# Routing weights applied to the expert rows where they are made, and attention's gathers adding straight into h

### What is the reference?

```python
h = tok(x, value)                                   # embedding and value terms, layer-normed, (32, 500, 128)
h = h + mingru(layernorm(h))
h = h + moe(layernorm(h))
h = h + cross_attention(layernorm(h))               # 8 heads of 16, keys and values of the other half of the batch
h = h + layernorm(h)                                # what the last block comes to in this kernel

def moe(x):                                         # E = 64 experts, K = 2, CAP = 256, D = 128, H = 64
    xf = x.reshape(-1, d)
    scores = sigmoid(xf @ gate_w.T)
    top_scores, top_idx = top_k(scores, K)
    top_scores = top_scores / (top_scores.sum(-1, keepdims=True) + 1e-20) * 2.5
    flat_e = top_idx.reshape(-1)
    pos = ...                                       # running count of each expert's pairs
    buf = zeros((E, CAP, d)).at[flat_e, pos].set(repeat(xf, K), mode='drop')
    h = silu(einsum('ecd,edh->ech', buf, w1)) * einsum('ecd,edh->ech', buf, w3)
    y = einsum('ech,ehd->ecd', h, w2)
    valid = (pos < CAP)[:, None]
    y_pairs = where(valid, y[flat_e, minimum(pos, CAP - 1)], 0.0)
    routed = (y_pairs.reshape(-1, K, d) * top_scores[..., None]).sum(axis=1)
    shared = silu(xf @ sw1) * (xf @ sw3) @ sw2
    return (shared + routed).reshape(bs, slen, d)
```

### Which lines change?

The rows of `x_rows` become 132 elements long: behind the 128 features stand the token's two raw scores and its two expert numbers. `front` writes these into the same tile and stores the row one iteration later. In `experts` a new function `shares` on VectorE works out, from each gathered row, the share of the expert that made it (seven operations on 128 x 4 elements in a step), and ScalarE applies it as the scale of the copy out of PSUM, which becomes four activations of 128 columns in place of one copy of 512. In `attention` the gathers carry an addition and write into h itself: a sequence's four first rows in one iteration, its four second rows in the next, once the first have landed. The scaling and both additions on VectorE and GpSimd go. GpSimd's order becomes: four gathers (second rows), split of q, four gathers (first rows), split of k; in the first four iterations both splits come ahead of all gathers. The setup of `attention` loses the work on shares and the clearing of `y_pairs`; the clearing of v moves from GpSimd to VectorE, and the waits for the DMA of ones move behind it.

```diff
@@ -18,6 +18,7 @@
...
 H, DH = 8, 16
+ROW = D + 4
 EPS = 1e-5
...
@@ -108,12 +109,11 @@
...
             "w_t": sb("w_t", [128, 6, 128]),
-            "top_scores": sb("top_scores", [T, NT, 2]),
-            "slots": sb("slots", [T, NT, 2]),
+            "slots": sb("slots", [T, NT, 2], I32),
             "who": sb("who", [128, E * 2], I32),
...
         dram = {
-            "x_rows": nc.dram_tensor("x_rows", (B * L, D), F32, kind="Internal").ap(),
+            "x_rows": nc.dram_tensor("x_rows", (B * L, ROW), F32, kind="Internal").ap(),
             "y_slots": nc.dram_tensor("y_slots", (SLOTS, D), F32, kind="Internal").ap(),
...
@@ -242,10 +242,12 @@
...
             def body(it):
-                if s := it(6):
-                    sp.wait_ge(x3_ready, s.b + 1)
+                if s := it(7):
+                    sp.wait_ge(masked, s.b + 1)
+                    sp.wait_ge(scores_set, s.b + 1)
                     sp.dma_start(dram["x_rows"][s.b * L:(s.b + 1) * L, :].rearrange("(c p) d -> p c d", c=C),
                                  x3[:, s.q4, :, :]).then_inc(rows_stored[s.q4], 16)
+                if s := it(6):
                     sp.wait_ge(x3t_copied, s.b + 1)
...
@@ -324,8 +326,7 @@
...
                 act.wait_ge(top_ready, s.b + 1)
-                act.activation(keep["top_scores"][:, bass.ds(s.tile(), C), :], top8[:, s.q2, :, 0:2],
-                               ACT.Sigmoid)
+                act.activation(x3[:, s.q4, :, D:D + 2], top8[:, s.q2, :, 0:2], ACT.Sigmoid).then_inc(scores_set, 1)
...
@@ -584,7 +585,7 @@
...
                 dve.wait_ge(dve_done, found)
-                return n.done(dve.tensor_copy(expert[:, s.q2, :, :], top_i[:, s.tile():s.tile() + C, 0:2]))
+                return n.done(dve.tensor_copy(x3[:, s.q4, :, D + 2:], top_i[:, s.tile():s.tile() + C, 0:2]))
...
@@ -593,9 +594,8 @@
...
                 lit = n.done(dve.tensor_tensor(
-                    hot[:, s.q2, :, :, :].rearrange("p c k e -> p (c k) e"),
-                    bc(expert_no[:, :], 1, 2 * C, [T, 2 * C, E]),
-                    bc(expert[:, s.q2, :, :].rearrange("p c k -> p (c k)"), 2, E, [T, 2 * C, E]), ALU.is_equal))
+                    hot[:, s.q2, :, :, :], expert_no[:, :].unsqueeze(1).unsqueeze(2).to_broadcast([T, C, 2, E]),
+                    bc(x3[:, s.q4, :, D + 2:], 3, E, [T, C, 2, E]), ALU.is_equal))
                 dve.wait_ge(dve_done, lit)
...
@@ -673,7 +673,9 @@
...
             dve.wait_ge(dve_done, both)
-            dve.tensor_tensor(keep["slots"][:, :, :], slot_0[:, :, :], late[:, :, :], ALU.add)
+            known = n.done(dve.tensor_tensor(slot_0[:, :, :], slot_0[:, :, :], late[:, :, :], ALU.add))
+            dve.wait_ge(dve_done, known)
+            dve.tensor_copy(keep["slots"][:, :, :], slot_0[:, :, :])
             dve.wait_ge(who_ready, 1)
...
@@ -862,7 +864,11 @@
...
         xt = sb("xt", [D, 4, L])
-        xs = sb("xs", [128, 4, 4, D])
+        xs = sb("xs", [128, 4, 4, ROW])
+        own = sb("own", [128, E, 2])
+        first = sb("first", [128, 2, 4])
+        total = sb("total", [128, 2, 4])
+        share = sb("share", [128, 2, 4])
         xst = sb("xst", [D, 2, 4 * 128])
...
@@ -927,6 +933,7 @@
...
                     pool.wait_ge(slots_turned, s.b - 3)
+                    pool.wait_ge(shares_ready, s.b - 3)
                 for u in range(4):
...
@@ -1020,13 +1030,37 @@
...
                         act.wait_ge(y_stored[s.q2], s.b2 * 16)
-                    act.copy(y[:, s.q2, :, :].rearrange("p (e u) d -> p e (u d)", e=2),
-                             y_ps[:, :, :2 * D]).then_inc(y_copied, 1)
+                    act.wait_ge(shares_ready, s.b + 1)
+                    for u in range(4):
+                        last = act.activation(y[:, s.q2, u, :], y_ps[:, u // 2, u % 2 * D:(u % 2 + 1) * D], ACT.Copy,
+                                              scale=share[:, s.q2, u:u + 1])
+                    last.then_inc(y_copied, 1)
...
         def _(dve):
+            n = Count(share_step)
+            dve.wait_ge(own_set, 1)
+
+            def shares(s):
+                dve.wait_ge(x_there[s.q4], s.b4 * 64 + 64)
+                if s.after(2):
+                    dve.wait_ge(y_copied, s.b - 1)
+                a, b = xs[:, s.q4, :, D], xs[:, s.q4, :, D + 1]
+                mine = own[:, 2 * s.b:2 * s.b + 2, :].rearrange("p e u -> p (e u)")
+                n.done(dve.tensor_tensor(first[:, 0, :], xs[:, s.q4, :, D + 2], mine, ALU.is_equal))
+                n.done(dve.tensor_tensor(first[:, 1, :], a, b, ALU.subtract))
+                both = n.done(dve.scalar_tensor_tensor(out=total[:, 0, :], in0=a, scalar=1e-20, in1=b, op0=ALU.add, op1=ALU.add))
+                dve.wait_ge(share_step, both)
+                n.done(dve.reciprocal(total[:, 1, :], total[:, 0, :]))
+                chosen = n.done(dve.tensor_tensor(first[:, 0, :], first[:, 0, :], first[:, 1, :], ALU.mult))
+                dve.wait_ge(share_step, chosen)
+                score = n.done(dve.tensor_tensor(first[:, 1, :], first[:, 0, :], b, ALU.add))
+                dve.wait_ge(share_step, score)
+                dve.scalar_tensor_tensor(out=share[:, s.q2, :], in0=first[:, 1, :], scalar=2.5, in1=total[:, 1, :],
+                                         op0=ALU.mult, op1=ALU.mult).then_inc(shares_ready, 1)
+
             def body(it):
...
@@ -1041,6 +1075,7 @@
...
                     dve.tensor_tensor(e_hid[:, s.q2, :], e_hid[:, s.q2, :], hid_ps[:, CAP:], ALU.mult).then_inc(e_hid_ready, 1)
+                    shares(s)
                 if s := it(4):
...
@@ -1128,23 +1160,20 @@
...
-        vec_from, pool_from = Count(vec_done), 3
+        vec_from, pool_from = Count(vec_done), 1
...
                 pool.memset(minus_half[:, :], -0.5).then_inc(pool_done, 1)
-                pool.memset(y[:, :, :, :], 0.0).then_inc(pool_done, 1)
-                pool.memset(v[:, :, :, :, :], 1.0).then_inc(pool_done, 1)
-                pool.wait_ge(pool_done, 3)
+                pool.wait_ge(pool_done, 1)
...
                              bc(one_row[:, :], 1, 4 * H, [SROW - NROW, 4 * H, L])).then_inc(ones_there, 16)
-                sp.wait_ge(ones_there, 16)
...
@@ -1181,17 +1200,22 @@
...
-            def gather(s, first, past):
-                if first == 0:
-                    if s.after(2):
-                        pool.wait_ge(combined, s.b - 1)
-                        pool.wait_ge(y_there[s.q2], s.b2 * 128)
-                for j in range(first, past):
+            def add_pairs(s, k, there):
+                if s.after(2):
+                    pool.wait_ge(there[s.q2], s.b2 * 64)
+                for c in range(C):
                     pool.indirect_dma_start(
-                        out=y[:, s.q2, j, :], out_offset=None, in_=dram["y_slots"],
-                        in_offset=bass.IndirectOffsetOnAxis(ap=slots_i[:, tile(s) + j // 2, j % 2:j % 2 + 1], axis=0),
-                        bounds_check=SLOTS - 1, oob_is_err=False,
-                    ).then_inc(y_there[s.q2], 16)
+                        out=h[:, tile(s) + c, :], out_offset=None, in_=dram["y_slots"],
+                        in_offset=bass.IndirectOffsetOnAxis(ap=slots[:, tile(s) + c, k:k + 1], axis=0),
+                        bounds_check=SLOTS - 1, oob_is_err=False, compute_op=ALU.add,
+                    ).then_inc(there[s.q2], 16)
+
+            def add_first(s):
+                add_pairs(s, 0, first_there)
+
+            def add_second(s):
+                pool.wait_ge(first_there[s.q2], s.b2 * 64 + 64)
+                add_pairs(s, 1, second_there)
...
@@ -1206,19 +1230,6 @@
...
-            def scale_second(s):
-                pool.wait_ge(y_there[s.q2], s.b2 * 128 + 128)
-                second = y[:, s.q2, :, :].rearrange("p (c k) d -> p c k d", k=2)[:, :, 1, :]
-                return n.done(pool.tensor_tensor(second, second, share[:, bass.ds(tile(s), C), 1:2].to_broadcast([T, C, D]),
-                                                 ALU.mult))
-
-            def add_second(s, scaled):
-                pool.wait_ge(first_added, done(s))
-                pool.wait_ge(pool_done, scaled)
-                here = h[:, bass.ds(tile(s), C), :]
-                pool.tensor_tensor(here, here, y[:, s.q2, :, :].rearrange("p (c k) d -> p c k d", k=2)[:, :, 1, :],
-                                   ALU.add).then_inc(combined, 1)
-
             def add_o(s):
...
@@ -1226,18 +1237,18 @@
...
-                if s := it(0):
-                    gather(s, 0, 5)
+                filling = it.i < 4
+                if s := filling and it(3):
+                    split_rest(s, 0, q_rest)
+                    split_rest(s, 1, k_rest)
                 if s := it(1):
-                    add_second(s, scale_second(s))
-                if s := it(3):
+                    add_second(s)
+                if s := not filling and it(3):
                     split_rest(s, 0, q_rest)
                 if s := it(0):
-                    gather(s, 5, 6)
```

(62 more changed lines are left out.)

### What did one profiled run look like?

The page is one execution under the profiler, slowest core; times in us unless marked ns, Lnnn a source line. Parts: engine busy times, 40 slices in busy tenths (PEclk is TensorE's granted clock), DMA queues, the critical chain, the costliest instruction groups (busy, mean ns, idle before and its releaser), DMA issues.

```text
span 1704.4 us, 25701 instructions
## 1 busy us (share of the span) xinstructions
PE 1338.6 (79%) x7435; PEld 683.6 (40%) x7435; DVE 1397.0 (82%) x3562; ACT 1229.7 (72%) x2662; POOL 1146.2 (67%) x1007
## 2 busy tenths in 40 slices
PE   0356666656659996048999999999999999999996
PEld 0144444434436664023444444444444444444442
DVE  4699999999955555137999999999999999999882
ACT  1689999999844442015778787878787878787876
POOL 5988998888457774876567666666666676765111
PEclk9877887887859998557999999999999999999998
DMA  1122222221136774147374746464656565555430
GB/s 47 27 65 57 57 61 63 56 57 55 52 85 175 196 200 111 30 57 79 54 92 61 84 65 86 64 79 67 81 63 77 65 79 62 74 66 70 60 49 19
DMA packets 175128, 125.67 MB, mean 74 GB/s; under 512 B 53713, under 2 KB 169020, under 8 KB 174988
## 3 DMA queue, kind: packets, MB, share of 16 engines
q1 hardware_dynamic: 140172, 98.67, 35.2%
q0 software_dynamic: 34816, 25.35, 7.5%
HBM read 48.90 MB, written 32.96 MB: 48 GB/s over the span
## 4 chain that ended last, share of the span: by engine, by line
PE 28%; DVE 19%; issue 6%; DMA 3%; POOL 3%; SPq 1%; ACT 1%; POOLq 0%; ACTq 0%
DVE top L1505 11%; PE s_ps L1360 8%; PE max_ps L1347 8%; PE o_ps L1378 8%; DVE h L1523 3%; DMA q_st<-top_rows 2%; PE misc L1336 2%; POOL y_pairs L1190 2%; PE misc L1328 1%; DVE top_parts L1513 1%; DVE o L1552 1%; SPq L1261 1%; DVE c_stats L1531 1%; DVE c_mom L1538 1%; DVE o_inv L1547 1%
## 5 line engine op out<-in xcount | busy, mean ns | idle before, releaser
L1423 ACT ACTIVATE p<-s_ps 125x500 f32<-125x500 f32 x1024 | 553.4, 591 | 163.1 <-PE s_ps L1360 154.2
L1505 DVE TENSOR_REDUCE top<-max_ps 125x2 f32<-125x1000 f32 x512 | 599.7, 1190 | 61.6 <-PE max_ps L1347 56.1
L1347 PE MATMUL max_ps<-k_st,q_st 96*125 96x500 bf16 x1024 | 389.8, 384 | 28.1 <-DVE top L1505 14.8
L1360 PE MATMUL s_ps<-q_st,k_st 98*125 98x500 bf16 x1024 | 401.7, 393 | 10.8 <-DMA q_st<-top_rows 6.9
L1190 POOL DMA_INDIRECT y_pairs<-y_slots,slots_i x256 | 328.5, 1283 | 71.9 <-issue 71.9
L1378 PE MATMUL o_ps<-p,v 125*17 125x500 f32 x2048 | 264.0, 588 | 0.3
L1360 PEld LDWEIGHTS s_ps<-q_st,k_st 98*125 98x125 bf16 x1024 | 138.0, 135 | 296.4 <-ACT p L1423 202.1
L266 POOL DMA_INDIRECT g<-in_L_tok_emb_table,ids_t x124 | 174.9, 1411 | 43.0 <-issue 30.9
L1347 PEld LDWEIGHTS max_ps<-k_st,q_st 96*125 96x125 bf16 x1024 | 141.1, 139 | 101.2 <-DVE top L1505 45.3
L1200 POOL TENSOR_TENSOR c_rstd<-c_var,minus_half 125x4 f32<-125x4 f32 x64 | 66.0, 1031 | 162.9 <-DVE c_var L1542 162.0
L931 POOL DMA_INDIRECT xs<-x_rows,who x128 | 120.9, 945 | 42.9 <-issue 37.8
(11 more groups left out here) (193 smaller groups left out, 2737.2 us busy)
## 6 DMA issues: line engine op xcount, KB each, us to landing
q_st<-q_parts SPq DMA_DIRECT2D x192, 125.0 KB, 5.0
k_st<-k_parts SPq DMA_DIRECT2D x192, 125.0 KB, 7.5
y_slots<-y SPq DMA_DIRECT2D x32, 256.0 KB
x_rows<-x SPq DMA_DIRECT2D x32, 250.0 KB
x_t<-x_t SPq DMA_DIRECT2D x32, 250.0 KB, 3.6
xt<-x_t SPq DMA_DIRECT2D x32, 250.0 KB
out_h<-res SPq DMA_DIRECT2D x32, 250.0 KB
w<-in_L_ffn_w SPq DMA_DIRECT2D x96, 64.0 KB
```

The lines of the kernel that those rows point to most:

```text
L1347: last = pe.matmul(max_ps[:T, t % 2, k, :L], q_st[:NROW, s.q4, head, c * T:(c + 1) * T], k_st[:NROW, s.q4 ^ 1, head, :], start=True, stop= ...
L1360: pe.matmul(s_ps[:T, k, :L], k_st[:, s.q4 ^ 1, head, c * T:(c + 1) * T], q_st[:, s.q4, head, :], start=True, stop=True).then_inc(products, 1)
L1423: act.activation(p[:, t // 4 % 2, t % 4, k, :], s_ps[:T, k, :L], ACT.Exp, scale=float(D) ** -0.5).then_inc(exps, 1)
L1505: dve.tensor_reduce(top[:, t // 8, t // 2 % 4, t % 2 * 2:t % 2 * 2 + 2], max_ps[:T, t % 2, :, :L], axis=AX.X, op=ALU.max, negate=True).the ...
```

### How long did it take before?

| What | Value |
|---|---|
| time, median of 3 runs (lowest to highest) | 1707.38 us (1704.12 to 1708.76) |
| time of the profiled execution | 1706.16 us |
| its span | 1704.4 us |
| busy share of PE, DVE, ACT, POOL over the span | 79%, 82%, 72%, 67% |
| 0 to 520 us, about `front`; DVE busy from 100 to 400 us | 292.9 of 300 us |
| 560 to 600 us, `experts`: PE, DVE, ACT, POOL busy | 38.6, 22.2, 16.4, 30.3 of 40 us |
| 680 to 800 us, `attention` fills: PE busy | 45.9 of 120 us |
| 1200 to 1600 us, `attention` full: PE, DVE, ACT, POOL busy | 389.0, 377.4, 326.6, 250.8 of 400 us |
| mean share of the DMA engines, 1200 to 1600 us | 0.56 |
| granted TensorE clock, 680 to 760 us and 1200 to 1600 us | 0.50 and 1.00 |

### Did it help?

Run time went up by 8.5%.

The changed kernel took 1850.64 us (median of 4 runs, 1849.59 to 1851.75) against 1707.2 us before: a ratio of 1.0846, 95% interval 1.0833 to 1.0859, or 143 us slower. The forecast was 1721 us.

A forecast was written before the change was run, and what follows sets the result against it. The prediction took full attention to be bound by TensorE. Its terms, +10 us for attention steps, +16 for experts and -12 for the fill, summed to +14 us, so 1721 us, range 1690 to 1758 us.

The forecast's parts named there:

- Full attention is TensorE's, and VectorE's relief can return 0.4 us a step at most: Full attention: score matmuls waited only 8.2 us for VectorE over 21 steps, so removing its additions returns at most 0.4 us each.
- Three more gathers at 1.28 us put the split of k 4.6 us back, net +0.4 us a step, +10 us: Attention: gathers between the splits of q and k delay the latter and its six DMAs; 27 steps, about +10 us.
- the landing of k and of the maxima's rows: Attention: k and the maxima's rows were estimated to land about 0.8 us too late.
- A k that lands fully 4.6 us late in 27 steps: Attention: k later by fully 4.6 us in 27 steps, less the 0.4, reaching far above the range; given a small chance.
- Experts: seven share operations of about 1.3 us overrun a slack of 0.8 us, +16 us: Experts: share operations ahead of VectorE's addition overrun the slack before TensorE overwrites the bank by 0.5 us; 32 steps, about +16 us.
- The fill gains 12 us: Start of attention, to the first score: shorter setup, no wait for multiply and add, splits pass several gathers; -12 us.
- Front hardly changes: Front, the stage before experts: hardly any change, with no term in the sum.

### Why was the prediction wrong?

The main cause is the price of a gather that adds. A plain indirect gather of 125 rows of 512 bytes keeps GpSimd 1.28 us, one with an addition 2.0 us (2.31 us from start to start, against 1.57). With the addition taken out of the 256 gathers, whose rows then overwrite h, and all else left as changed, the kernel took 1730.55 us in place of 1850.64 us: the ratio to the kernel before fell from 1.0846 to 1.0148. With the addition put into the gathers of the kernel before and nothing else, the ratio rose from 1 to 1.0504, some 86 us. The price weighs most in the order that the change gave to GpSimd's list: in the order of the kernel before it cost the changed kernel 44 us (1769.99 against 1726.38 us) and not 120.

How this reaches the end of the program: from the split of q to the addition of o, GpSimd holds a stretch on which a step of attention turns. The change put four gathers into it where three had been, and each took 0.7 us more. VectorE waited about 2.9 us in each step for the sum of h and o, with the next maxima behind it in its list. TensorE then waited 1.9 us, and after the wait it ran for some 5 us a step at a granted clock of 0.5 (1.2 GHz), on average over that window; its mean clock from 1000 to 1600 us was 0.92 in place of 1.00. Its scores led, over VectorE's remainder of q, to GpSimd's next split of q, so that the delay came round again. A step of attention, as the mean of all 31, grew from 27.84 to 31.13 us, 102 us in all; a full step, before the pipeline drains, grew from 28.71 to 32.73 us. With the adding gathers in the places of the kernel before, the mean step was 28.68 us at a clock of 1.00 and the kernel took 1769.99 us. There the trace puts the step on the gathers and on the landing of the first rows, not on the stretch between the split of q and the addition of o, so that this run shows that the places matter but not how many gathers the stretch can hold.

The record of 2.0 us on GpSimd can be read with the Trainium skill, "Perfetto Trace Analysis", section "DMA Instruction — SWDGE (GPSIMD)": the recorded end of such a DMA is where the last core has written its descriptors, and not where the data have moved. That fits the 86016 packets more on the software queue, 336 for each of the 256 gathers, at nearly the same bytes. That the descriptors themselves cost the time is argued from this and was not isolated.

Point by point:

- **Full attention is TensorE's, and VectorE's relief can return 0.4 us a step at most.** The first half is right, the return was nil. With plain gathers in the old places VectorE's work from 1000 to 1600 us fell from 567.5 to 513.1 us, and the mean step was 27.97 us against 27.84.
- **Three more gathers at 1.28 us put the split of k 4.6 us back, net +0.4 us a step, +10 us.** This is the step that failed. The forecast priced the adding gather by the rows of the plain one. It also followed the wrong end of GpSimd's list: it watched the landing of k and of the maxima's rows. TensorE waited for these no longer than before (33.8 us in the whole run against 36.6 for the rows), and a transfer of k took 4.6 us from issue to landing in place of 7.5. The addition of o, later in the same list, came late instead. With the plain price a full step was 28.98 us, 0.3 us above before, so the forecast of 0.4 us was near for that price; with the real price it was +4.0 us. A k that lands fully 4.6 us late in 27 steps, to which the forecast gave a small chance, would have come to a like time (113 us more for attention), but the waits show another mechanism.
- **Experts: seven share operations of about 1.3 us overrun a slack of 0.8 us, +16 us.** The mechanism was right, the size not: the stage grew by 6.2 us. The timeline of the changed kernel shows the share operations between VectorE's last product and its addition, and TensorE's next group into the bank that the addition reads:

```profile
573.07 0.42 DVE L1077 TENSOR_TENSOR e_hid<-e_hid,b_bank 128x256 f32<-128x256 f32 x1
573.41 0.15 DVE L1052 TENSOR_TENSOR first<-xs,own 128x4 f32<-128x4 f32 x1
...
574.21 0.16 DVE L1061 SCALAR_TENSOR_TENSOR share<-first,total 128x4 f32<-128x4 f32 x1
574.29 0.68 DVE L1082 TENSOR_TENSOR h<-h,b_bank 125x512 f32<-125x512 f32 x1
...
575.12 1.11 PE L986 MATMUL b_bank<-shared,s_hid 128*125 128x128 f32 x8
```

  They start at 573.41 and the addition at 574.29, so they cost 0.88 us and not 1.3. The records of neighbours overlap, and seven times 163 ns with gaps counted too much. The addition ends at 574.97 and TensorE's group starts 0.15 us later, where the kernel before had 0.8 us between them. That group now starts 1.05 us behind the one ahead of it instead of 0.84 (the medians over the stage), 0.2 us a step or 7 us in 32 steps, about what the stage grew by.
- **The fill gains 12 us.** With plain gathers it did: from the last shared addition to the first score 72.6 us instead of 85.0. With adding ones it was 87.8 us, since the first four iterations are little but gathers on GpSimd; up to the first addition of o the fill then lost 21 us. Even with plain gathers little of the gain lasted: up to the first addition of o, only 1.6 us of it were left (161.3 us against 162.9).
- **Front hardly changes.** This term was put at nothing, and it lost 15.3 us. The stores of the rows wait for ScalarE's scores, and they now leave together with the last embedding gather of an iteration. With only this order put into the kernel before, experts started 10.4 us later and the ratio was 1.0044 (1.0029 to 1.0058). With the store late but not behind the scores the time did not move (1.0006). Some 5 us of front are left unexplained.

Without the adding price the changed kernel took 1730.55 us; the forecast of 1721 us is that of a kernel whose gathers add for nothing. That these two lie within 10 us is in part luck. By the traces the plain one lost 14.5 us in front where nothing was forecast, 4.8 us in experts where 16 were, gained 1.6 us in the fill where 12 were, and lost 5.6 us over the steps where 10 were.

### What carries over to other kernels?

A flag on a DMA that "does the addition for free" must be priced on the engine that writes the descriptors: look there for the instruction's own duration and for the queue's packet count, and measure one such instruction before counting on it. Work taken off an engine that is not the limit (VectorE's 2.6 us a step) pays nothing, while 0.7 us more on each gather of an in-order helper can reach the limiting engine by any later entry of the helper's list; follow every entry, not only the first one that moves. And a wait of about 2 us on TensorE costs more than itself if the granted clock falls behind it.

### What did the runs show of the hardware?

- An indirect gather with an addition costs GpSimd 2.0 us against 1.28 us plain (125 rows of 512 bytes; 2.31 against 1.57 us from start to start), whether it writes into h or into a scratch tile, and the software queue's packets rise by 336 for each gather (34816 to 120832 in all).
- TensorE's granted clock and its waits, 1000 to 1600 us: with waits of up to 0.7 us, spread over the step, it stayed at 1.00 (the changed kernel with its adding gathers in the old places, TensorE busy 565.0 us); with waits of up to 1.1 us it stayed at 1.00 too (the kernel before with adding gathers, busy 543.6 us). In the changed kernel TensorE was busy 554.1 us at 0.92 on average, and 0.56 us of work in a stretch of 2.5 us was followed by 4 us at 0.50.
- Where three DMAs were issued within 0.3 us (two stores of about 250 KB and a gather), the gather's reader waited 1.86 us; with the stores 3.1 us ahead of the gather the trace lists no wait for the gather in that stretch. That the three slow each other down is argued from their times and was not isolated.
